# Second x tile held back behind the first, later loads in the schedule, ten idle products on TensorE

## The edit

A constant HOLD_ROW names row 5 of tile 0, the fifth in the order of loading. After the mixer's constants SyncE waits until both halves of that row have landed, and only then issues tile 1. In the schedule the constants are assumed to take 14.5 us instead of 8.3, and a row of x 1.45 us instead of 1.6 (tile 0) or 1.75 (the others). A new stage, bridge, puts ten products of 128 columns with the identity on TensorE in group 1, to be placed after its last idft and the last gelu of group 0; their result is not read.

```diff
@@ -58,6 +58,8 @@
 LOAD_ORDER = (1, 3, 2, 4, 5, 6, 0, 7)
 LOAD_SOME = (1, 2, 3, 0, 7)
 
+HOLD_ROW = 5
+
 
 SUMMED = ((1, 4), (2, 5), (3, 6))
 SUM_TILES = (4, 5, 6)
@@ -149,6 +151,8 @@
 
 WARM = 110
 
+BRIDGE = 10
+
 HOP = 280
 
 LAG = 3000
@@ -173,14 +177,14 @@
         return (stage, g, k) if g >= 0 else None
 
 
-    put("DMA", 8300, 0, "load_consts")
+    put("DMA", 14500, 0, "load_consts")
     for t in range(TILES):
         for r in loaded(t):
             after, prev = [], last_user(t, r)
             if prev:
                 u, q = prev
                 after = [("terms", u, TERM_OPS - 1) if q in KEPT_ROWS else ("rows", u, freed_by(u, q) - added(u, -1) - 1)]
-            put("DMA", 1750 if t else 1600, 0, "load_x", t, r, after)
+            put("DMA", 1450, 0, "load_x", t, r, after)
         for n, (dst, src) in enumerate(SUMMED if t in SUM_TILES else ()):
             put(f"LAG{t}_{n}", LAG, 0, f"landed{t}_{n}", t, n, [("load_x", t, dst)])
             put(f"SUM{t}_{n}", 8000, 0, f"load_sum{t}_{n}", t, n, [("issue_sum", t, n)])
@@ -260,6 +264,8 @@
         put("DVE", 750 + 650 * nt, w, "h1", g, 0, [("y", g, (STAGES - 1, nt - 1)), old("affine", g - 2)])
         put("POOL", 400 + 550 * nt, w, "std1", g, 0, [("h1", g, 0)])
         put("ACT", 60 + 415 * nt, w, "xhat", g, 0, [("std1", g, 0), old("xhat_T", g - 1)])
+        if g == 1:
+            put("PE", 225 * BRIDGE, w, "bridge", g, 0, [("idft", g, (STAGES - 1, nt - 1)), ("gelu", 0, (NE - 1, 1))])
         put("PE", 110 * nt, w, "xhat_T", g, 0, [("xhat", g, 0)])
         after = [("xhat_T", g, 0), old("gate", g - 1), old("ffn1", max(g - 2, min(g - 1, 0)), (NE - 1, PAIRS - 1))]
         if g > 1:
@@ -600,6 +606,7 @@
             load_tile(0)
             for n, (dst, src) in enumerate(mixer_w):
                 eng.dma_start(dst, src).then_inc(S["mixer_loaded" if n else "spread_loaded"], 16)
+            eng.wait_ge(x_row[place(0, HOLD_ROW)], XROW * landings(0, HOLD_ROW))
             for t in (1, 2):
                 load_tile(t)
             for e in range(NE):
@@ -896,6 +903,10 @@
                         eng.wait_ge(S["product_summed"], 2 * n + m + 1)
                         last = mm(CHAIN[t][:, CONVOLVED], idft[:, m, :], prod[:, m, t, :], False, m == 1)
                     last.then_inc(S["filtered"], 1)
+                if stage == "bridge":
+                    eng.wait_ge(S["gelu_done"], PAIRS * NE)
+                    for _ in range(BRIDGE):
+                        mm(bank[FFN1_BANK[1]][:, 0:P], ident[:, :], wc[:, 0:P])
                 if stage == "xhat_T":
                     eng.wait_ge(S["xhat_ready"], g + 1)
                     for t in range(nt):
```

## What the kernel has to compute

```python
def reference(x, cls_tok, ...):                    # x: 128 x 64 x 64 x 128
    # 1. depthwise 3x3 convolution, then mean over 8x8 windows: 64 tokens an image
    y = lax.conv_general_dilated(x, conv_w, (1, 1), [(1, 1), (1, 1)], ..., feature_group_count=C) + conv_b
    h = reduce_window(y, 0, add, (1, 8, 8, 1), (1, 8, 8, 1), 'VALID') / 64
    h = concatenate([cls_tok, h], axis=1)          # 65 tokens
    # 2. mixer on the normalised tokens: three causal convolutions along the tokens by FFT,
    #    each followed by a product with a projection
    x_ = einsum('btw,wvs->btvs', layernorm(h), W_proj)
    y = x_[..., 0]
    for i in range(3):
        y = irfft(rfft(y) * Ff[..., i]) * x_[..., i + 1]
    h = h + y
    # 3. mixture of 8 experts, computed in full, two of them selected by token
    xn = layer_norm(layernorm(h))
    o = gelu(xn @ W1[e] + b1[e]) @ W2[e] + b2[e]   # for each e; hidden width 512
    return h + layer_norm(layernorm(h) + sum of the top 2 o[e] by confidence)
```

## The kernel as it stood

| | |
|---|---|
| time, median of 3 runs | 262.03 us (261.97 to 262.37) |
| the profiled execution | 261.06 us, span of its slowest core 259.0 us |
| spans of the 8 cores | 253.6 to 259.0 us |
| TensorE busy, weight loads | 215.0 us (83%), 196.1 us |
| VectorE busy | 165.3 us (64%) |
| ScalarE, GpSimd busy | 111.9 us, 98.5 us |
| moved by DMA | 40.87 MB |
| chain that ended last | PE 44%, DVE 22%, DMA 15%, issue 6% |

### Profiler output for the unedited kernel

The page is one execution under the profiler, slowest core; times in us unless marked ns, Lnnn a source line. Parts: engine busy times, 40 slices in busy tenths (PEclk is TensorE's granted clock), DMA queues, the critical chain, the costliest instruction groups (busy, mean ns, idle before and its releaser), DMA issues.

```text
span 259.0 us, 4701 instructions; the slowest of 8 cores (253.6 to 259.0 us)
## 1 busy us (share of the span) xinstructions
PE 215.0 (83%) x1659; PEld 196.1 (76%) x1659; DVE 165.3 (64%) x473; ACT 111.9 (43%) x309; POOL 98.5 (38%) x131
## 2 busy tenths in 40 slices
PE   0039949999689999299999896999999999999960
PEld 0015948899588877199979895879999999989850
DVE  0035998999995878788996999898650534231000
ACT  0005405003884600451544154664249856568740
POOL 0000783015699538910512037611112452124433
PEclk9999999999999999869999997999999999999996
DMA  3999997999999998999999900210000000000000
GB/s 74 221 283 263 361 327 240 314 269 316 216 339 350 326 330 202 176 187 261 285 269 271 235 13 0 94 20 3 0 4 0 1 12 11 3 0 0 17 7 10
DMA packets 15927, 40.87 MB, mean 158 GB/s; under 512 B 3072, under 2 KB 5152, under 8 KB 15904
## 3 DMA queue, kind: packets, MB, share of 16 engines
q1 hardware_dynamic: 11600, 33.14, 41.7%
q0 software_dynamic: 1296, 4.72, 10.0%
q10 hardware_dynamic: 3008, 2.71, 4.5%
HBM read 40.03 MB, written 0.53 MB: 157 GB/s over the span
## 4 chain that ended last, share of the span: by engine, by line
PE 44%; DVE 22%; DMA 15%; issue 6%; POOL 4%; ACT 4%; ACTq 4%; POOLq 0%; DVEq 0%
PE bank L721 43%; DMA xb<-in_x 15%; DVE xb L1187 6%; DVE xb L1205 4%; DVE xb L1216 2%; ACT hid L926 2%; ACTq L955 2%; POOL rstd L630 1%; DVE prod L1296 1%; DVE terms L1233 1%; ACTq L574 1%; POOL xb L694 1%; DVE terms L1230 1%; DVE bn L1091 1%; DVE prod L1304 1%
## 5 line engine op out<-in xcount | busy, mean ns | idle before, releaser
L926 ACT ACTIVATE hid<-bank,b1s 128x256 f32<-128x256 f32 (+2 forms) x160 | 57.5, 435 | 47.7 <-PE bank L721 45.3
L721 PE MATMUL bank<-w2s,hid 128*128 128x128 f32 x512 | 64.7, 275 | 1.0 <-ACT scaled L926 1.0
L721 PEld LDWEIGHTS bank<-w2s,hid 128*128 128x128 f32 x512 | 60.8, 192 | 1.2 <-ACT hid L926 1.2
L707 POOL TENSOR_TENSOR acc<-acc,scaled 128x256 f32<-128x256 f32 (+1 forms) x40 | 28.9, 724 | 67.1 <-ACT scaled L926 66.0
L1187 DVE TENSOR_TENSOR xb<-xb 128x1024 f32<-128x1024 f32 x31 | 39.7, 1290 | 6.0 <-DMA xb<-in_x 5.7
L721 PE MATMUL bank<-xn_hi,w_hi 128*128 128x256 f32 x96 | 32.1, 334 | 0.9 <-ACT hid L926 0.4
L1205 DVE TENSOR_TENSOR xb<-xb 128x384 f32<-128x384 f32 (+2 forms) x32 | 29.2, 911 | 0.7
L721 PE MATMUL bank<-xn_lo,w_hi 128*128 128x256 f32 x96 | 27.6, 288 | 0.0
L721 PE MATMUL bank<-xn_hi,w_lo 128*128 128x256 f32 x96 | 27.6, 288 | 0.0
L721 PE MATMUL bank<-wc,ident_sb 128*128 128x128 f32 x220 | 26.9, 276 | 0.0
L721 PEld LDWEIGHTS bank<-wc,ident_sb 128*128 128x128 f32 x220 | 25.7, 192 | 0.7 <-issue 0.7
(11 more groups left out here) (131 smaller groups left out, 330.6 us busy)
## 6 DMA issues: line engine op xcount, KB each, us to landing
xb<-in_x SPq DMA_DIRECT2D x39, 512.0 KB, 12.6
xb<-in_x SPq DMA_DIRECT2D x24, 256.0 KB, 14.9
xb<-in_x POOLq DMA_DIRECT2D x9, 512.0 KB, 8.5
xb<-in_x ACTq DMA_DIRECT2D x8, 256.0 KB, 16.0
w_stage<-in_w SPq DMA_DIRECT2D x8, 256.0 KB, 14.6
w2s<-in_w SPq DMA_DIRECT2D x8, 256.0 KB, 14.7
spread_sb<-in_whole SPq DMA_DIRECT2D x1, 576.0 KB, 3.3
out_dram<-ot ACTq DMA_DIRECT2D x6, 64.0 KB, 2.1
```

The lines of the kernel that those rows point to most:

```text
L707: eng.tensor_tensor(acc[:, g % 2, 0:nt], acc[:, g % 2, 0:nt], scaled[:, k % 2, 0:nt, :], ALU.add)\
L721: return nc.tensor.matmul(o, lhsT, rhs, start=start, stop=stop)
L926: return nc.scalar.activation(o, i, f, **kw)
```

## A guess before measuring

It took VectorE's early reductions, x transfers until about 146 us and TensorE from about 110 us as limits. 262.0 less 1.5 (hold) and 1.2 (products) gave 259.3 us, between 256.0 and 263.2; faster 0.65.

## Measured

Run time went up by 0.75%.

The changed kernel took 264.56 us, the median of 20 runs, against 262.0 us for the kernel before in as many runs. The ratio is 1.0075, with a 95% interval of 1.0051 to 1.0100: it is slower by about 2 us. For three kernels only one or two counted times stand, without an interval.

The account below looks back on a forecast made before the run.

Parts of the forecast that it names:

- The later loads in the schedule: Scheduler's assumed load durations: compute the same, may change the stage order on every engine; counted as nothing.
- The adverse case: Hole in saturated transfers, or row sums ahead of first group's mixing chain, while the clock falls: 264 us; slower 0.24.
- a hole in the transfers: The hold on tile 1 might leave the saturated DMA transfers empty for 1 to 2 us; part of the slower case.
- The hold of tile 1: Removes 0.6 MB of tile 1 before tile 0's row 5, about 2 us; VectorE and transfers move forward, 1.5 us counted.
- The ten products: About 1.1 us inside the 3.56 us gap before group 1's transposes; 2.4 us if the clock holds, half counted: 1.2 us.
- is paid out at the end: TensorE almost always busy from about 110 us: earlier work before then, or faster TensorE after, shortens the end; no separate size.

Follow-up runs that it names:

- later loads alone: The kernel before with only the schedule's assumed load durations changed (constants 14.5 us, x rows 1.45 us), no hold, no idle products: 0.9960 of before, 261.84 us.

## Looking back

### Why the prediction was wrong

It said 259.3 us, faster with a chance of 0.65; the kernel became slower, by a ratio of 1.0075 (1.0051 to 1.0100).

The main cause is an exchange in the order of stages on GpSimd that the change brings about through the scheduler: the first accumulating load of tile 6 (a transfer that adds a row of x onto one that has landed) is issued ahead of the class token's last inverse root, and the second ahead of its last scaling. Such a load has to wait for a row of x to land. On one of the four cores (of eight) on which this gave TensorE its longest standstill, GpSimd stood still for it for 8.74 us, until 116.6 us, and with it stood VectorE (3.06 us, for the inverse root), ScalarE (4.53 us, for the class token's last scaling) and in the end TensorE, 3.91 us, after which its clock was 0.70 and 0.62 in two stretches of five microseconds. With the class token's two stages put back ahead of the loads and all else of the change kept, the median span of the cores fell from 259.9 to 253.5 us, where the kernel before has 257.4. With the exchange alone put into the order that the scheduler makes from the new assumed durations of the transfers without the idle products, a kernel that had taken 0.9960 of the time before took 1.0336. With only the inverse root put back, and the scaling still behind the loads, the median span stayed at 259.5 us: the wait through ScalarE then stops TensorE in place of the one through VectorE.

The Trainium skill says in its page "Perfetto Trace Analysis", in the section "Tensor Engine Instruction (MATMUL, LD_WEIGHTS)", that the queues of ScalarE, VectorE and GpSimd are strictly first in, first out. The trace agrees for GpSimd: VectorE had finished the class token's statistics at 114.03 us, but the inverse root started at 117.27 us, 0.65 us after the load that had waited 8.74 us.

Why the scheduler made the exchange can be read from its own numbers. On each engine it places next the stage that it counts as able to start first:

```
us in the scheduler's own time          before   later loads alone   the change
first row of tile 6 landed (assumed)    108.66        104.48          104.48
the class token's statistics done        95.14        100.27          105.22
```

The new durations put the loads later only for the first tiles: 14.5 us for the constants is more than 8.3, but 1.45 us a row is less than 1.75, and for tile 6 the landing is assumed 4.2 us earlier than before. The idle products stand in the schedule with 2.25 us, and they and what they displace push the class token's sums from 100.27 to 105.22 us, past the assumed landing of the row, so the load goes first. On the chip both came later, but not by the same: the statistics were done at 114.03 us, 8.8 us after the assumed moment, and the row landed at 116.6 us, 12 us after it. An order chosen by 0.74 us was wrong by 2.6. The durations alone left the class token ahead, and so did the products alone with the durations of before (landing assumed at 108.68 us, statistics at 96.73): each part was harmless, at 0.9960 (0.9917 to 1.0004) and 0.9980 (0.9932 to 1.0029), and the two together without the hold cost 1.0072 (1.0032 to 1.0112).

Step by step:

- "The later loads in the schedule compute the same but may change the order of stages ...; I count nothing for it." This is the step that failed, and it decided the sign: the new order was the larger part of this change, with a loss of some 6 us in one exchange; the change without that exchange had a median core some 4 us faster than before. It should have been counted as the largest risk. The adverse case named the order too, but another exchange, VectorE's row sums ahead of the mixing of the first group, and a hole in the transfers. The order does have such an exchange one group on, the sums of tile 3 ahead of group 1's mixing; with the new durations alone it moved group 1's transposes from 107.6 to 111.7 us, without costing anything at the end. That the adverse case's 264 us lies next to the measured 264.56 is luck.
- The hold of tile 1 until row 5 of tile 0 has landed: counted as 1.5 us gained. Alone it measured 0.9982 (0.9947 to 1.0017). Tile 1 was issued 12 us later, yet VectorE waited 2.23 and 0.77 us for tile 0's rows instead of 2.16 and 0.90 (on the slowest core of each), its five sums of these rows took 9.2 us instead of 9.0, and tile 0's convolution started at 36.9 us against 36.2 (medians of the cores). The estimate that 0.6 MB of tile 1 stood in the way, worth about 2 us, was not borne out. What the rows were held up by instead was not tested. A thinner stretch of the transfers, the hole that was feared, was there, 219 against 311 GB/s for 3 us, and cost nothing either.
- The ten products: counted as 1.1 us of work, and as 1.2 us gained if the clock held behind them. They take 2.40 us, since each is two matmul records and the price had been taken per record. With them alone they still fitted into the gap, which went from 3.56 to 0.59 us, and the clock of the five microseconds after it went from 0.51 to 1.00, on seven of eight cores. So the clock was held, more surely than counted, but the kernel took 0.9980 of before (0.9932 to 1.0029): the 1.2 us did not show. The Trainium skill's page "TensorE: Matmul & The Clock Gate", in "The HAM clock gate", says that the array is throttled by default and that activity releases it; these rows agree, as the clock stays up where idle work fills the gap.
- "What ... makes TensorE faster after it, is paid out at the end": with the products alone it wasn't. Tile 3's convolution started 1.1 us earlier, tile 5's 0.6 us, tile 6's not at all, and group 2's transposes stood at 156.5 us against 156.4. TensorE is nearly always busy from 110 us on, but its work between 110 and 157 us also waits for VectorE's sums, and those for the transfers; a busy share of 29.78 in 30 us between 170 and 200 us says nothing of that stretch. That it is these waits that took the gain up is what the rows suggest, and was not isolated.
- In the changed kernel both of these mechanisms were overtaken: on six of eight cores group 1's transposes had no long gap before them any more, and the standstill with its fall of the clock ended at 121 to 122 us on four of them instead of near 107 us, and had another reason.

What stays open: with the class token put first the clock was still below 1.00 after 115 us on four of eight cores. The two counted times of that kernel, 256.11 and 259.31 us, are too few for an interval, so how much faster than before its slowest core is isn't known, nor which part of the new order makes its median core 4 us faster. On two of eight cores of the changed kernel, the slowest among them, the standstill of TensorE came earlier and from another wait of the same kind: GpSimd waited for rows of tile 5 (3.16, 1.98 and 2.93 us) ahead of group 1's inverse root, and TensorE 3.88 us for the transposes. What that costs was not isolated.

### What to carry to other kernels

An assumed duration in a scheduler that fixes the order of in-order engines is part of the kernel: after any change to it, even one that adds only idle work, compare the stage order of every engine, and look first at stages that wait for a transfer to land and now stand ahead of something short which other engines need. A wait of 11 us on GpSimd with nothing behind it that others needed was free; one of 8.74 us in front of the class token's last two stages cost about 6 us. Two short stages on two paths can hide behind each other: putting the inverse root alone first left the median core at 259.5 us, against 259.9. And a change in three parts is worth three runs: here two parts that measured nothing alone made the loss together.

### What the runs showed of the hardware

- An fp32 product of 128 columns shows as two matmul records and costs about 0.24 us (20 records of ten products in 2.40 us); whoever takes the price of a record for that of a product has half of it.
- A standstill can be paid again after it ends. On the slowest core of the kernel with the exchange alone, TensorE had been idle for 9.32 us until 124.63 us; its clock was 0.50 in the next five microseconds too, with TensorE fully busy, and 0.92 in the five after them (length, busy PE, PEld, DVE, ACT, POOL, clock, DMA share, GB/s):

```profile
120.00:125.00 5.00, 0.37 (x1) 0.37 (x2) 3.76 (x10) 0.00 (x0) 3.87 (x7) 0.50 1.02 297
125.00:130.00 5.00, 5.00 (x25) 4.93 (x25) 4.59 (x22) 2.60 (x7) 1.08 (x2) 0.50 1.06 264
130.00:135.00 5.00, 5.00 (x36) 4.54 (x35) 2.88 (x5) 1.20 (x4) 0.00 (x0) 0.92 0.98 235
```

- Holding back the second tile's transfers from 12.44 until 24.47 us brought the first tile's rows in no earlier (its five sums took 9.2 us against 9.0) and left the time as it was (0.9982), though the DMA share between 12.5 and 24.5 us was 1.04 with and without the hold.
